# A two-layer graph network: query rows in a PSUM bank of their own, early chunks among the table's groups, and a split division

### What does this kernel compute?

```python
Q = (x @ WQ); K = (x @ WK); V = (x @ WV)           # heads of 16
Eh = edge_attr @ WE
score = K[src] * Q[dst] / sqrt(16) * Eh
score = exp(clip(score.sum(-1), -5, 5))
wV = segment_sum(V[src] * score, dst); Z = segment_sum(score, dst)
x = layernorm(x + batchnorm(x + wV / (Z + 1e-6)))
# layer 1
xl = x @ W; e = leaky_relu(a_src[src] + a_dst[dst])
alpha = softmax of e over the edges of each dst
out = segment_sum(alpha * xl[src], dst) + bias_gat
h = relu(batchnorm(out @ W1 + b1)); h = relu(batchnorm(h @ W2 + b2))
return layernorm(x + h + x)
```

### What does the change do?

Layer 0: ps_own gets a bank of its own; to keep within the banks, the two buffers of the turned sums (ps_turn) now lie in one. The sum of c no longer waits for the query rows of c + 2; query rows of c + 3 are made right behind the sum of c, ahead of the spreading, and wait only until those of c + 2 are copied. Turning the sums of c now waits until the sums of c - 1 are added (before: c - 2).

Ahead of the loop: six chunks instead of five are projected directly, and each stands behind one of the table's groups 13, 15, ... 23 instead of after all 25. In layer 1's last four chunks the slots are summed ahead of the addition, and odd sums lie in a spare bank. In the last stage the sums go to their layout by one DMA instead of two, and the division of odd groups is a copy on ScalarE and a multiplication on GpSimd.

```diff
-AHEAD = 5
+BETWEEN = (13, 15, 17, 19, 21, 23)
+AHEAD = len(BETWEEN)
...
-        ps_own = ps_sums[:, 2 * (D + H):2 * (D + H) + D]
-        ps_turn = ps("ps_turn", [P, 2, CE])
+        ps_turn = ps("ps_turn", [P, 2, CE // 2])
+        ps_own = ps("ps_own", [P, CE])[:, 0:D]
...
             def make_q(c, u):
                 pe.wait_ge(window_in[u % 4], landed(c, u % 4, 16, 4))
-                if isinstance(c, int) and 0 < c < 3:
+                if not (isinstance(c, int) and c == 0):
                     pe.wait_ge(q_kept, c)
...
             def sum_up(c, u):
...
                 pe.wait_ge(sums_out, c - 1 + LEAD)
-                pe.wait_ge(q_kept, min(c + 3, NC) if isinstance(c, int) else c + 3)
...
             def turn_sums(c, u):
                 b = u % 2
                 pe.wait_ge(sums_out, c + 1 + LEAD)
-                pe.wait_ge(added, c - 1 + LEAD)
+                pe.wait_ge(added, c + LEAD)
...
             def body(c, u, peeled):
                 sum_up(c, u)
+                if not (peeled and c + 3 >= NC):
+                    make_q(c + 3, (u + 3) % U)
                 if not (peeled and c + 2 >= NC):
                     spread_out(c + 2, (u + 2) % U)
                 turn_sums(c, u)
-                if not (peeled and c + 3 >= NC):
-                    make_q(c + 3, (u + 3) % U)
...
+            for g in range(NG):
+                if g == BETWEEN[0]:
+                    pe.wait_ge(made, 5)
+                if g in BETWEEN:
+                    turn_x(BETWEEN.index(g))
+                project(g)
+                if g in BETWEEN:
+                    project_x(BETWEEN.index(g))
...
+                draining = done(4) and not done(1)
+                if draining:
+                    sum_slots(c + 1, (u + 1) % U)
                 add_up(c, u, window)
-                if not done(1):
+                if not draining and not done(1):
                     sum_slots(c + 1, (u + 1) % U)
...
-            sp.dma_start(m["den_row1"].unsqueeze(0), acc[0:1, 1, :]).then_inc(den_out, 16)
-            sp.wait_ge(den_out, 16)
-            sp.dma_start(den[:], m["den_row1"].rearrange("(p n) -> p n", p=P)).then_inc(den_in, 16)
+            sp.dma_start(den[:], acc[0:1, 1, :].rearrange("a (p n) -> a p n", p=P)).then_inc(den_in, 16)
...
+            for g in range(1, NG, 2):
...
+                pool.wait_ge(lin1_kept, g // 2 + 1)
+                nc.gpsimd.tensor_tensor(acc[:, 0, at(g, SG)], acc[:, 0, at(g, SG)], acc[:, 1, at(g, SG)],
+                                        ALU.mult).then_inc(odd_divided, 1)
```

More of the change, by code:

```diff
@@ L113, in over_groups_ahead, with turn_of, turn_of_x @@
         body(g, g % slots)
+def turn_of(g):
+    return g + sum(1 for after in BETWEEN if after < g)
+def turn_of_x(c):
+    return BETWEEN[c] + 1 + c
 def exists(g):
@@ L207, in build @@
         m["inv_rows"] = dram("inv_rows", [H, NP])
-        m["den_row1"] = dram("den_row1", [NP])
         m["inv_row1"] = dram("inv_row1", [NP])
@@ L337, in store_kv @@
             def store_kv(g):
-                sp.wait_ge(taken, 2 * g + 2)
+                sp.wait_ge(taken, 2 * turn_of(g) + 2)
                 sp.dma_start(kv_rows[g], kv_out[:, g % STAGES].rearrange("p k d -> p (k d)")).then_inc(kv_stored[g % STAGES], 16)
@@ L355, in _ @@
             sp.dma_start(base_all_i[:], m["base_table"].partition_broadcast(P)).then_inc(base_back, 16)
-            for g in range(9, NG - 6):
+            for g in range(9, 13):
                 store_kv(g)
@@ L359, in _ @@
             load_bases(sp, m, bases[0:4], 0)
+            sp.wait_ge(local_stored, 16)
             for u in range(4):
+                store_kv(3 * u + 13)
                 load_window(u, u)
-            sp.wait_ge(local_stored, 16)
-            for u in range(2):
+                store_kv(3 * u + 14)
                 load_local(u, u)
[L365 to L369, removed]
+                store_kv(3 * u + 15)
                 load_edges(u, u)
@@ L435, in _, with project @@
             pe.wait_ge(kv_weights_in, 16)
-            for g in range(NG):
+            def project(g):
                 for piece, (first, end) in enumerate(XK_PIECES):
@@ L439, in _ @@
                         pe.wait_ge(xk_in[piece], 16)
-                if g >= 2:
-                    pe.wait_ge(taken, 2 * g - 2)
+                i = turn_of(g)
+                if i >= 2:
+                    pe.wait_ge(taken, 2 * i - 2)
                 for k in range(T):
-                    mm = nc.tensor.matmul(ps_pair[:, g % 2, k // 2, at(k % 2, 2 * D)], nodes_x[:, g, k], wkv, start=True, stop=True)
+                    mm = nc.tensor.matmul(ps_pair[:, i % 2, k // 2, at(k % 2, 2 * D)], nodes_x[:, g, k], wkv, start=True, stop=True)
                     if k % 2 == 1:
                         mm.then_inc(projected, 1)
-            pe.wait_ge(made, 5)
             def turn_x(c):
@@ L456, in project_x @@
             def project_x(c):
-                g = NG + c
+                i = turn_of_x(c)
                 pe.wait_ge(x_kept, c + 1)
-                pe.wait_ge(taken, 2 * g - 2)
+                pe.wait_ge(taken, 2 * i - 2)
                 for k in range(K):
-                    mm = nc.tensor.matmul(ps_pair[:, g % 2, k // 2, at(k % 2, 2 * D)], x_ahead[:, c % 2, at(k, P)], wkv,
+                    mm = nc.tensor.matmul(ps_pair[:, i % 2, k // 2, at(k % 2, 2 * D)], x_ahead[:, c % 2, at(k, P)], wkv,
                                           start=True, stop=True)
@@ L543, in _, with keep_kv @@
             lead(act, [sums_out], LEAD)
-            for g in range(NG):
+            def keep_kv(g):
                 if g >= STAGES:
                     act.wait_ge(kv_stored[g % STAGES], 16 * (g // STAGES))
+                i = turn_of(g)
                 for half in range(2):
-                    act.wait_ge(projected, 2 * g + half + 1)
+                    act.wait_ge(projected, 2 * i + half + 1)
                     nc.scalar.activation(kv_out[:, g % STAGES, 2 * half:2 * half + 2].rearrange("p k d -> p (k d)"),
-                                         ps_pair[:, g % 2, half], ACT.Identity).then_inc(taken, 1)
+                                         ps_pair[:, i % 2, half], ACT.Identity).then_inc(taken, 1)
             def keep_x(c):
@@ L553, in keep_x @@
                 if c >= 2:
-                    act.wait_ge(projected, 2 * (NG + c - 1))
+                    act.wait_ge(projected, 2 * turn_of_x(c - 2) + 2)
                 nc.scalar.copy(x_ahead[:, c % 2], ps_ahead[c % 2][:]).then_inc(x_kept, 1)
             def take_x(c):
-                g = NG + c
+                i = turn_of_x(c)
                 for half in range(2):
-                    act.wait_ge(projected, 2 * g + half + 1)
+                    act.wait_ge(projected, 2 * i + half + 1)
                     nc.scalar.copy(kv[:, c, 2 * half:2 * half + 2, 0:2 * D],
[L562 to L568, removed]
+                                   ps_pair[:, i % 2, half].rearrange("p (k d) -> p k d", d=2 * D)).then_inc(taken, 1)
+            for g in range(NG):
+                if g in BETWEEN:
+                    keep_x(BETWEEN.index(g))
+                keep_kv(g)
+                if g in BETWEEN:
+                    take_x(BETWEEN.index(g))
             def keep_sums(c, u):
@@ L680, in _ @@
             for first, end in CLEAR_PIECES:
-                dve.wait_ge(projected, 2 * end)
+                dve.wait_ge(projected, 2 * turn_of(end - 1) + 2)
                 nc.vector.memset(acc[:, 1, first * G:end * G], ATTN_EPS).then_inc(clear, 1)
@@ L684, in _ @@
             one_hot_turned(1, 1)
-            dve.wait_ge(taken, 2 * NG + 2)
+            dve.wait_ge(taken, 2 * (NG + AHEAD))
             attend(0, 0)
@@ L688, in _ @@
             value(0, 0)
-            dve.wait_ge(taken, 2 * (NG + AHEAD))
             dve.wait_ge(clear, 1 + len(CLEAR_PIECES))
@@ L1107, in edges1 @@
         ps_sum = ps("ps_sum1", [P, 2, CE // 2])
-        ps_iota = ps("ps_iota1", [P, G])[:, 0:W]
+        ps_spare = ps("ps_spare1", [P, G])
+        ps_iota = ps_spare[:, 0:W]
+        sums_at = lambda c, b: ps_spare if isinstance(c, int) and c >= NC - 4 and c % 2 == 1 else ps_sum[:, b]
         regs = ctx.enter_context(ExitStack())
@@ L1224, in sum_up @@
                 pe.wait_ge(slots_summed, c + 1)
-                for k in range(K):
-                    nc.tensor.matmul(ps_sum[:, b, 0:W], xg[:, u, k, 0:D], pw[:, b, k], start=(k == 0), stop=(k == K - 1))
-                nc.tensor.matmul(ps_sum[:, b, W:2 * W], ones, pws[:, b], start=True, stop=True).then_inc(summed, 1)
+                tiles = -(-LAST // P) if isinstance(c, int) and c == NC - 1 else K
+                for k in range(tiles):
+                    nc.tensor.matmul(sums_at(c, b)[:, 0:W], xg[:, u, k, 0:D], pw[:, b, k], start=(k == 0), stop=(k == tiles - 1))
+                nc.tensor.matmul(sums_at(c, b)[:, W:2 * W], ones, pws[:, b], start=True, stop=True).then_inc(summed, 1)
             for c in range(3):
@@ L1379, in add_up @@
```

(30 more changed lines are left out.)

### What did one profiled run look like?

One profiled execution on the slowest core, in us unless ns is written; L12 is line 12 of the kernel. 1 busy time (PEld: TensorE's weight loads), 2 busy tenths in 40 slices (PEclk: granted clock), 3 DMA queues, 4 the chain that ended last, 5 costly groups with the idle time before them and its releaser, 6 DMA issues. The chain is left out here.

```text
span 5879.8 us, 84494 instructions
## 1 busy us (share of the span) xinstructions
PE 3739.5 (64%) x20678; PEld 2886.8 (49%) x20679; DVE 3231.2 (55%) x9533; ACT 1157.5 (20%) x4808; POOL 3271.3 (56%) x3437
## 2 busy tenths in 40 slices
PE   7666656666676666666684656666666566666577
PEld 5444444444454444545453445444444444444455
DVE  4555555555565555555562555555555555555566
ACT  3111111111111111111111222222222222222234
POOL 4555555555555555555535466666666666666641
PEclk8777777777767677766777555555555555555558
DMA  6444444444454444444423222222222222222213
GB/s 234 136 133 138 134 135 136 134 137 140 138 142 134 135 139 132 137 135 139 137 91 115 71 51 50 51 50 50 50 50 50 50 51 50 50 50 51 50 37 136
DMA packets 433128, 592.20 MB, mean 101 GB/s; under 512 B 210923, under 2 KB 291125, under 8 KB 430949
## 3 DMA queue, kind: packets, MB, share of 16 engines
q0 software_dynamic: 132560, 328.87, 21.8%
q1 hardware_dynamic: 298678, 255.32, 15.8%
q10 hardware_dynamic: 1840, 7.43, 0.3%
HBM read 556.41 MB, written 34.03 MB: 100 GB/s over the span
## 5 line engine op out<-in xcount | busy, mean ns | idle before, releaser
L415 POOL DMA_INDIRECT kv_g<-kv_table,idx x1641 | 1559.3, 950 | 1336.6 <-PE ps_sum L507 774.9
L1168 POOL DMA_INDIRECT xg<-xl_table,idx x1661 | 1582.5, 953 | 990.0 <-issue 466.0
L1226 PE MATMUL ps_sum<-pw,xg 128*128 128x64 f32 x3328 | 819.2, 428 | 475.8 <-DVE pws L1367 338.1
L1226 PEld LDWEIGHTS ps_sum<-pw,xg 128*128 128x128 f32 x3328 | 741.0, 328 | 637.7 <-DVE pws L1367 427.0
L507 PE MATMUL ps_sum<-kv_g,hot 128*64 128x136 f32 x3328 | 388.1, 371 | 955.6 <-ACT qw L584 868.4
L507 PEld LDWEIGHTS ps_sum<-kv_g,hot 128*64 128x64 f32 x3328 | 245.1, 176 | 1068.2 <-ACT qw L584 946.1
L489 PE MATMUL ps_pair<-w,eat 128*128 128x128 f32 x3328 | 693.5, 373 | 0.0
L674 DVE TENSOR_TENSOR acc<-acc,ps_turn 128x128 f32 x416 | 119.5, 287 | 1016.7 <-remote 641.8
L489 PEld LDWEIGHTS ps_pair<-w,eat 128*128 128x128 f32 x3328 | 590.1, 267 | 114.2 <-issue 114.2
L1217 PE MATMUL ps_tops<-ident,col 64*128 64x64 f32 x832 | 285.5, 445 | 304.4 <-DVE col L1345 185.2
L1262 ACT COPY third<-newm 128x64 f32 x416 | 102.4, 246 | 1816.5 <-remote 991.2
(11 more groups left out here) (174 smaller groups left out, 5344.9 us busy)
## 6 DMA issues: line engine op xcount, KB each, us to landing
eat<-in_edges SPq DMA_DIRECT2D x416, 256.0 KB
local<-local_table SPq DMA_DIRECT2D x832, 64.0 KB
xg<-xl_table,idx POOLq DMA_INDIRECT x1661
kv_g<-kv_table,idx POOLq DMA_INDIRECT x1641
xw<-in_xt SPq DMA_DIRECT2D x416, 32.0 KB
adw<-ad_row SPq DMA_DIRECT2D x416, 32.0 KB
kv_table<-kv_out SPq DMA_DIRECT2D x25, 512.0 KB
xl_table<-xl SPq DMA_DIRECT2D x25, 264.0 KB, 2.6
```

Source lines behind the costliest of these rows:

```text
L415: nc.gpsimd.indirect_dma_start(out=kv[:, u, k, 0:2 * D], out_offset=None, in_=m["kv_table"], in_offset=bass.IndirectOffsetOnAxis(ap=idx[:, ...
L1168: nc.gpsimd.indirect_dma_start(out=xg[:, u, k], out_offset=None, in_=m["xl_table"], in_offset=bass.IndirectOffsetOnAxis(ap=idx[:, u // B, ...
L1226: nc.tensor.matmul(ps_sum[:, b, 0:W], xg[:, u, k, 0:D], pw[:, b, k], start=(k == 0), stop=(k == K - 1))
```

### How fast was the old version?

| what | value |
|---|---|
| median of 3 runs | 5886.87 us (5868.76 to 5905.33) |
| the profiled execution | 5881.81 us, span 5879.8 us |
| PE, DVE, ACT, POOL busy | 3739.5, 3231.2, 1157.5, 3271.3 us |
| mean granted TensorE clock | 0.636 |
| layer 0's loop | from about 100 us to about 2980 us |
| layer 1's loop | about 3150 us to 5748 us |
| last stage | 5748 us to the end |

### What was predicted before the run?

The prediction took a ring of waits between engines to pace layer 0's loop, with no engine filling it. Its terms, 125 us, about 7 us and nothing to 5 us, were summed as 5887 less 135; it predicted 5755 us, range 5540 to 5900.

### Faster or slower?

New time over old: 0.9652, so faster.

The changed kernel takes 5677.81 us (median; 5676.18 to 5682.9) against 5883.94 us before: a ratio of 0.9652, with a 95% interval of 0.9624 to 0.9679. That is 206 us less, 3.5%.

What follows compares the result with a forecast made beforehand.

Steps and rivals of the forecast that it cites:

- The wait for the copy leaves the ring: Layer 0's loop, paced by a ring of waits: the ordinary wait for the query rows' copy, about 133 us, goes.
- What ordinary chunks gain: Layer 0's loop: half of the 0.6 us ordinary wait kept as gain, 0.3 us a chunk, 125 us over 416 chunks.
- The long halts stay: Layer 0's loop: 54 long halts, 360.6 us under "remote" at VectorE, 6.7 us each, were expected to stay.
- the halts come oftener as TensorE runs denser, and the shared bank of the turned sums ties it to VectorE: Layer 0's loop: ten per cent more halts cost about 95 us against 40 gained, 5940 us; no separate chance given.
- Ahead of the loop, "nothing to 5 us": Before layer 0's loop: the same projections run in another place, plus a sixth, costing about nothing to 5 us.
- The last stage, 7 us forecast: Last stage: one DMA of 2.99 us goes, twelve 0.58 us divisions leave VectorE, some given back; together about 7 us.
- The sum: Whole kernel: all terms together were put at 5887 less 135, 5752 us.

### Why was the prediction right in direction and range, and where it missed?

The main cause of the outcome: in layer 0's loop TensorE no longer stands still between making query rows and the next sum until ScalarE has copied those rows. The loop went from 6.92 to 6.44 us a chunk, 201.6 us over 416 chunks, out of 206 us in all. Four kernels show it as a square. All of them have the query rows in a bank of their own; the ratios are to the kernel before:

| | sum waits for the copy | sum doesn't wait |
|---|---|---|
| rows made at a chunk's end | 5882.26 us, ratio 1.0006 | 5694.11 us, ratio 0.9661 |
| rows made ahead of the spreading | 5692.74 us, ratio 0.9653 | 5677.81 us, ratio 0.9652 (the change) |

Only the corner with both the late place and the wait is slow, and it is as slow as the kernel with the shared bank. So the bank by itself is worth nothing. What counts is that TensorE has other work while the copy runs, and either schedule gives it that: of 1600 us TensorE stood 494.0 us behind the copy before, 138.3 us with the late place and no wait of the sum, and 22.5 us with the early place and the wait. No run tried either schedule with the shared bank. The Trainium skill's page "PSUM — Partial Sum Buffer", under "PSUM bank collisions raise a hardware error", says to guard PSUM with semaphores by bank and quadrant (more simply by bank) and not by address. No run here breaks that rule; the runs show only what guarding cost.

Point by point:

- **"The wait for the copy leaves the ring": right.** TensorE's sums stood 494.0 us of 1600 in it before and not at all after. All idle time ahead of the sums fell less, from 537.7 to 205.1 us.
- **What ordinary chunks gain, 125 us forecast: too small.** The prediction took the 360.6 us of long halts, seen at VectorE, off the 494.0 us and had 133 us or 0.6 us a chunk left as the ordinary wait. That split was near the truth: 49 of TensorE's waits for the copy were over 5 us, 349.0 us together, and the 114 shorter ones sum to 145.0 us. What was wrong was to keep only half of it, 0.3 us a chunk. Chunks without a long halt (up to 8 us from one addition of VectorE to the next) went from 5.50 to 4.69 us, 0.81 us faster, some 335 us over the loop: more than the whole ordinary wait. VectorE's ordinary wait for the turned sums, which the prediction left out of the gain, fell with it from 161.8 to 52.7 us of 1600; how the rest is made up was not taken apart.
- **"The long halts stay": wrong.** What the long chunks, over 8 us, took beyond the mean of the ordinary ones rose from 592 us (118 chunks, 10.52 us) to 726 us (141 chunks, 9.84 us). That gave 134 us of the 335 back. So the prediction came inside its range partly by luck: it forecast 132 us less where 206 came, and had one term 210 us too small and the other at nothing instead of a loss of 134. The count of halts alone is no measure: the kernel with the late place and no wait of the sum had 116 long chunks, of 10.65 us beside 4.83 us, and its loop was nearly as short, 2680.4 us.
- **The rival, "the halts come oftener as TensorE runs denser, and the shared bank of the turned sums ties it to VectorE": half right.** They came 19% oftener (141 by 118), and 134 us for that is about 70 us for each ten per cent, where the rival had 95. What it had far too small was the gain on the other side: 40 us, against 335. The tie cost 0.6 us of waiting in 1600.
- **Ahead of the loop, "nothing to 5 us": a little worse, 7.4 us.** The six chunks among the table's groups push the table's end out, so the first gather of K and V starts at 97.83 instead of 79.43 us and the first addition at 112.6 instead of 105.2 us.
- **The last stage, 7 us forecast: 5.5 us.** One DMA less gave 1.3 us and not 2.99, since the one that is left takes 3.52 us. The halved division gave 4.8 us: VectorE, now quicker through the groups, waits for the third and largest of the three DMAs that spread the reciprocals, which lands 18.04 us after they begin in the kernel after and which it formerly came to later.
- **The sum.** The terms named there, 125 and 7 less nothing to 5, give 127 to 132 us and not 135. Layer 1 had no term; the stretch with it got 6.2 us shorter. With only layer 0's loop put back, everything outside it is worth 0.2% (ratio 0.9983, 0.9966 to 0.9999).

What the halts are. For up to 7 us signals of TensorE reach nobody, although its matmuls are recorded: a turning of the sums recorded at 1544.02 us released VectorE at 1550.75 us. With GpSimd's four indirect gathers of a chunk replaced by plain copies of as many rows, GpSimd issuing them still, not one of 415 chunks took over 8 us and the loop ran at 4.17 us a chunk; with indirect gathers of those same ordered rows it ran at 6.45 us with 141 long chunks. So they come with the indirect instruction (0.96 us each, against 0.55 us for a plain copy), or with the time it takes there, not with the bytes, nor with scattered addresses. The traces also show when a halt ends. All 125 unbroken runs of eight gathers (less than 1 us between two) in the loop of the kernel after fall in long chunks, and VectorE's next addition starts 1.5 to 2.3 us after the run's last gather; before the change there were 82 such runs, all in long chunks too. GpSimd needs 5.0 us for a chunk's gathers (four of 0.95 us with 0.30 us between them), and ordinary chunks at 4.69 us are faster than that, at 5.50 us they were not. That GpSimd therefore falls behind more often and works off two chunks in one run would explain why the halts grew; no run shows it.

The Trainium skill's page "DMA: Bandwidth & Descriptors", under "SWDGE vs HWDGE vs iDMA", says that for DMAs issued from GpSimd, direct and indirect, software there computes the descriptors and writes them to rings in SBUF. Here both kinds went through the software queue and only one brought halts, so that alone doesn't explain them. How an indirect gather holds TensorE's signals stays open: whether by its work on GpSimd or only by keeping GpSimd busy 5.0 us a chunk instead of about 2.2 wasn't told apart, nor whether the end of GpSimd's run lets the signals through or only comes ahead of them.

The granted clock did not start the halt that begins at 1544 us. It was 1.00 (2.4 GHz) from 1544 to 1550 us, while TensorE was busy for 2.55 us of 6, and fell to 0.51 (about 1.2 GHz) from 1550 to 1553 us, behind the halt. The Trainium skill's "TensorE: Matmul & The Clock Gate", "Part 1: The HAM clock gate", says that the slow clock is the default and that activity releases it. The trace agrees as far as this halt goes: the slow clock follows it. It makes the first chunk behind the halt dearer: the eight matmuls of a sum took 0.68 us at 1544.23 us and 1.18 us at 1554.95 us, at a granted clock of 0.50.

### What carries over to other kernels?

When one engine must wait for another's copy because two tiles share a PSUM bank, ask how much work lies between making the tile and the wait: placing other matmuls there (20 of a chunk's 32 here) gave as much as removing the wait, 3.5% either way, and a separate bank without either gave nothing. Where signals of an engine arrive late, every hand-over in the ring is dear. And when a gain is priced from a mean, part the chunks into ordinary and halted ones first, and give each a term: here the first gained 335 us and the second lost 134. Then ask what the halts go with. Without the indirect gathers the loop ran at 4.17 us a chunk instead of 6.44, far more than the change moved. As long as they stay, GpSimd's own 5.0 us for a chunk's gathers is a floor, so I estimate that the halts hold at most the 1.4 us a chunk above it.

### What did the runs show of the hardware that was not expected?

- Indirect gathers of 128 rows of 1 KB, issued by GpSimd at 0.96 us each, go with halts of TensorE's signals of up to 7 us; plain copies of the same number of rows from the same engine, 0.55 us each, show none. The kernel as a whole took 5677.81 us with the gathers and 4736.97 us with plain copies (one run, with the first 512 rows of the table for every chunk).
- The halts go with long unbroken runs of gathers: each of the 125 runs of eight in the kernel after lies in a long chunk, and the signals come about 2 us after the run's last gather.
- In a halt, matmuls already recorded as done, and TensorE's own next ones at over 1 us apart, stand beside waits that end "remote". A matmul's recorded end is modelled; the start of the instruction that waits for it is the better witness.
- Which rows of the table are gathered, and in what order, made no difference that one run shows: 5684.58 us with the first 512 rows in order, 5677.81 us with the graph's indices.
